# Moving half of a router and its scatters into the next batch of a fused two-layer attention and FFN kernel

## The edit

The router's last two comparisons, its ranks, weights, positions and slots move from the end of batch b to the start of batch b + 1, ahead of the gate product there; its first three operations move behind the hidden products. `positions` writes in another PSUM bank. The eight scatters are issued as 4, 2 and 2, around the residual and the first hidden chunks, with the indices read from `slots_all`; a copy of the slots falls away. The last step of both layer norms moves from VectorE to GpSimd (except for batch 0, and the last rows of the second norm). Two row buffers, `xn1_even` and `xn1_odd`, alternate.

```diff
@@ -453,6 +454,8 @@
                 after(pe, y0_sb, 4 * b + g)
+                if g == 0 and b >= 2:
+                    pe.wait_ge(slot_sb, b)
                 o = [six[h * VW:(h + 1) * VW, 4, 0:T] for h in range(GH)]
...
@@ -570,7 +574,6 @@
                 pe.wait_ge(qA_sb, 2 * b + 1)
-                after(pe, slot_sb, b)
                 keys(b, 1)
...
@@ -581,6 +584,8 @@
                 values(b)
+                if b >= 2:
+                    positions(t - 1, six[:, 4, :])
                 if not first:
...
@@ -641,10 +646,10 @@
                 up(b, 7)
-                heads_back(b, 3)
                 pe.wait_ge(hid_sb, 8 * b + 7)
...
                     norm_T0(b + 1)
+                heads_back(b, 3)
                 down(b, 5)
...
@@ -652,9 +657,7 @@
                     keys(b + 1, 0)
-                if not first:
-                    if not final:
-                        pe.wait_ge(qA_sb, 2 * b + 3)
+                if final:
                     positions(t, banks[1][:, :])
...
@@ -1234,8 +1237,8 @@
                 dve.wait_ge(rs_sem, b + 1)
-                if xn is xn1:
-                    after(dve, cells_sent, 16 * TT * TOPK * b)
+                if xn is xn1_odd:
+                    dve.wait_ge(cells_sent[1], 16 * TT * TOPK * (b // 2))
                 for t in range(TT):
...
@@ -1319,25 +1322,26 @@
-            def router(b, part, bank=banks[1], last=False):
-
-                n = [(0, 5, 8, 15)[part]]
+            def router(b, part, bank=banks[1]):
+
+                n = [(0, 5, 8, 15, 3)[part]]
...
                     ins.then_inc(route, 1)
-                    dve.wait_ge(route, 19 * b + n[0])
+                    dve.wait_ge(route, ROUTE * b + n[0])
                 four, kths = [P, TT, NE, NE], [P, TT, TOPK, NE]
+                other, own = r_sc[:].unsqueeze(2).to_broadcast(four), r_sc[:].unsqueeze(3).to_broadcast(four)
                 if part == 0:
...
                                                   op0=ALU.mult, op1=ALU.add))
-                    other, own = r_sc[:].unsqueeze(2).to_broadcast(four), r_sc[:].unsqueeze(3).to_broadcast(four)
                     link(dve.tensor_tensor(out=r_ge[:], in0=other, in1=own, op=ALU.is_ge))
...
                                            op=ALU.mult))
+                if part == 4:
                     link(dve.tensor_tensor(out=r_gt[:], in0=other, in1=own, op=ALU.is_gt))
...
@@ -1366,8 +1370,6 @@
                     link(dve.tensor_reduce(out=r_slot4[:], in_=r_tmp[:], axis=AX.X, op=ALU.add))
-                    if not last:
-                        link(dve.tensor_copy(slots_cur[:], r_slot4[:]))
                     dve.tensor_copy(slots_all[:, bass.ds(TT * b, TT), :], r_slot4[:]).then_inc(slots_sb, 1)
...
@@ -1394,6 +1396,12 @@
+            def rest_of_router(b, bank):
+                router(b, 4)
+                router(b, 1)
+                router(b, 2)
+                router(b, 3, bank)
+
             def batch(b, first, final):
...
@@ -1413,6 +1421,9 @@
                     out_T(t)
+                if b >= 2:
+                    rest_of_router(t - 1, six[:, 4, :])
+                if not first:
                     gate_s(t, banks[0][:, :])
...
@@ -1432,8 +1443,6 @@
                     hadamard_lo()
-                if not first:
-                    normalise(t, xn1, mv1, rs1, rs1_sb, xn1_sb)
                 maxima(b, 2)
...
@@ -1443,26 +1452,21 @@
                 hidden(b, 4)
-                if not final:
-                    normalise(b + 1, xn0, mv0, rs0, rs0_sb, xn0_sb)
                 maxima(b, 3)
...
                 heads_out(b, 2)
-                if not first:
-                    router(t, 0)
                 hidden(b, 6)
...
                 if not first:
-                    router(t, 1)
-                    router(t, 2)
+                    router(t, 0)
                 if not final:
                     keys(b + 1, 0)
-                if not first:
-                    router(t, 3)
+                if final:
+                    rest_of_router(t, banks[1])
...
@@ -1720,6 +1725,12 @@
+            def normalise(b, xn, mv, rs, rs_sem, xn_sem):
+                pool.wait_ge(rs_sem, b + 1)
+                for t in range(TT):
+                    pool.tensor_scalar(out=xn[:, t, :], in0=xs_all[:, 2 * b + t, :], scalar1=mv[:, t, 0:1],
+                                       scalar2=rs[:, t:t + 1], op0=ALU.subtract, op1=ALU.mult).then_inc(xn_sem, 1)
+
             pool.wait_ge(pow_made, 4)
...
@@ -1736,33 +1747,39 @@
-            def send_rows(b, xn, slots):
+            def send_rows(b, first, count):
...
                 pool.wait_ge(slots_sb, b + 1)
-                for tt in range(TT):
-                    for k in range(TOPK):
-                        pool.indirect_dma_start(
-                            out=rows_dram, out_offset=bass.IndirectOffsetOnAxis(ap=slots[:, tt, k:k + 1], axis=0),
-                            in_=xn[:, tt, :], in_offset=None, bounds_check=CELLS * P - 1, oob_is_err=False)\
-                            .then_inc(cells_sent, 16)
-
-            def batch(b, first, final, send=True):
+                for n in range(first, first + count):
+                    tt, k = n // TOPK, n % TOPK
+                    pool.indirect_dma_start(
+                        out=rows_dram,
+                        out_offset=bass.IndirectOffsetOnAxis(ap=slots_all[:, TT * b + tt, k:k + 1], axis=0),
+                        in_=(xn1_even, xn1_odd)[b % 2][:, tt, :], in_offset=None, bounds_check=CELLS * P - 1,
+                        oob_is_err=False).then_inc(cells_sent[b % 2], 16)
+
+            def batch(b, first, final):
                 t = b - 1
-                if not first:
-                    pool.wait_ge(rs0_sb, b + 1)
-                if not first and send:
-                    send_rows(t - 1, xn1, slots_cur)
+                if b >= 2:
+                    send_rows(t - 1, 0, 4)
                 if not first:
                     residual(t)
+                if b >= 2:
+                    send_rows(t - 1, 4, 2)
                 hidden_lo(b, 0)
-                hidden_lo(b, 1)
                 if not first:
                     inverse_root(t, ve1, rs1, ve1_sb, rs1_sb)
+                    after(pool, cells_sent[t % 2], 16 * TT * TOPK * (t // 2))
+                    normalise(t, (xn1_even, xn1_odd)[t % 2], mv1, rs1, rs1_sb, xn1_sb)
+                hidden_lo(b, 1)
+                if b >= 2:
+                    send_rows(t - 1, 6, 2)
                 hidden_lo(b, 2)
-                hidden_lo(b, 3)
                 if not final:
                     inverse_root(b + 1, ve0, rs0, ve0_sb, rs0_sb)
+                    normalise(b + 1, xn0, mv0, rs0, rs0_sb, xn0_sb)
+                hidden_lo(b, 3)
                 for j in range(4, NJ):
...
@@ -1782,15 +1799,15 @@
             pool.wait_ge(rope_made, 6)
-            batch(1, False, False, False)
+            batch(1, False, False)
             for b in range(2, NB - 1):
...
             inverse_root(t, ve1, rs1, ve1_sb, rs1_sb)
-            send_rows(t - 1, xn1, slots_cur)
-            send_rows(t, xn1_last, slots_all[:, TT * t:TT * t + TT, :])
+            send_rows(t - 1, 0, TT * TOPK)
+            send_rows(t, 0, TT * TOPK)
...
```

More of the change, by code:

```diff
@@ L51 @@
 PACK = 4
+ROUTE = 18
 UNIT0 = GROUP * (NG1 - 1)
@@ L80, in build @@
         slots_all, prob_all = sb("slots_all", [P, NT, TOPK], I32), sb("prob_all", [P, NT, TOPK])
-        slots_cur = sb("slots_cur", [P, TT, TOPK], I32)
         tile_cell, tile_pack = sb("tile_cell", [P, NG1 * GROUP], I32), sb("tile_pack", [P, NG1 * GROUP // PACK], I32)
@@ L128, in build @@
         waited = sa("waited", [P, 1])
-        xn1, xn1_last = sa("xn1", [P, TT, D]), sa("xn1_last", [P, TT, D])
+        xn1_even, xn1_odd = sa("xn1_even", [P, TT, D]), sa("xn1_odd", [P, TT, D])
         gate0 = sa("gate0", [P, TT, D])
@@ L215, in build @@
             "rden0_sb", "y0_sb", "yT0l_sb", "gf_sb", "sgf_sb", "x1_sb", "route", "slot_sb"))
-        zeros_made, cells_cleared, slots_sb, cells_sent = (sem(n) for n in (
-            "zeros_made", "cells_cleared", "slots_sb", "cells_sent"))
+        zeros_made, cells_cleared, slots_sb = (sem(n) for n in ("zeros_made", "cells_cleared", "slots_sb"))
+        cells_sent = [sem("cells_sent_even"), sem("cells_sent_odd")]
         qk1_ps, v1_ps, qT1_ps, kT1_ps, s1_ps, y1_ps, yT1_ps, o1_ps = (sem(n) for n in (
@@ L357, in _ @@
             sp.wait_ge(tables_made, 1)
-            sp.wait_ge(cells_sent, 16 * TT * TOPK * NB)
+            for sent in cells_sent:
+                sp.wait_ge(sent, 16 * TT * TOPK * NB // 2)
             c = cells(0, GROUP)
@@ L480, in down, with norm_T1 @@
                 last.then_inc(down_ps, 1)
-            def norm_T1(b, bank, xn=xn1):
+            def norm_T1(b, bank):
+                xn = (xn1_even, xn1_odd)[b % 2]
                 pe.wait_ge(xn1_sb, 2 * b + 2)
@@ L504, in positions @@
             def positions(b, bank, totals=False):
```

(9 more changed lines are left out.)

## The program it belongs to

```python
xn = layernorm(x)                                  # [8, 256, 256]
s = attention0(xn, W_qkv, W_o)                     # 16 heads of 16, alibi bias, causal
g = silu(fwht(silu(xn @ W1.T) * (xn @ W3.T)) @ W2.T)   # hidden 1024
x = x + s * g
xn = layernorm(x)
s = attention1(xn, wq, wk, wv, wo)                 # 16 heads of 128, rmsnorm, rope, softcap
# routed FFN of the second block
scores = sigmoid(xn @ gate_w.T) + gate_b           # 16 experts
weights, indices = top_k(scores, 4); weights /= weights.sum(-1)
shared_out = silu(xn @ w1s) * (xn @ w3s) @ w2s
h3 = silu((xn @ w1r[e]) * (xn @ w3r[e]))           # every expert e
x = x + s * silu(shared_out + sum(weights[e] * (h3 @ w2r[e])))
```

## The kernel as it stood

| | before |
|---|---|
| median of 3 runs | 1366.03 us (1360.82 to 1368.21) |
| profiled execution, its own time | 1364.2 us |
| span of its trace | 1362.4 us |
| mean granted TensorE clock | 0.975 |
| busy: TensorE, weight loads | 1257.5 us (92%), 1095.7 us (80%) |
| busy: VectorE, ScalarE, GpSimd | 847.7, 596.2, 472.7 us |
| first block, batch by batch | 51.5 us a batch, of which TensorE busy 47.7 to 50.0 us |
| chain that ended last | PE 82%, DVE 8%, issue 4%, ACT 3%, another core or an unknown queue 2% |

### Profiler output for the unedited kernel

How to read it: one execution, slowest core, us unless ns; L and a number is a source line. 1 busy time by engine, 2 the same in 40 slices (tenths; PEclk the granted TensorE clock), 3 DMA queues, 4 the chain that set the end, 5 groups by cost and what they waited for, 6 DMA issues and landing times.

```text
span 1362.4 us, 25374 instructions
## 1 busy us (share of the span) xinstructions
PE 1257.5 (92%) x9326; PEld 1095.7 (80%) x9326; DVE 847.7 (62%) x1733; ACT 596.2 (44%) x1351; POOL 472.7 (35%) x488
## 2 busy tenths in 40 slices
PE   5699989999988879999988899999999999999996
PEld 4588878778777757777767888899999999998995
DVE  4647567557556654434447777776666767676785
ACT  3333323323323335555544444445454545555552
POOL 0112332332431220000028787644434344434442
PEclk9799999989999989999999999999999999999998
DMA  5754224234100953333331221100000000000000
GB/s 203 280 194 152 104 103 151 78 129 148 47 33 27 346 188 105 105 103 103 109 121 53 67 65 47 63 1 32 1 1 32 1 32 1 1 1 1 1 32 32
DMA packets 63674, 112.20 MB, mean 82 GB/s; under 512 B 6977, under 2 KB 36033, under 8 KB 62017
## 3 DMA queue, kind: packets, MB, share of 16 engines
q1 hardware_dynamic: 57408, 93.79, 19.6%
q0 software_dynamic: 6144, 16.79, 3.7%
HBM read 49.86 MB, written 60.69 MB: 81 GB/s over the span
## 4 chain that ended last, share of the span: by engine, by line
PE 82%; DVE 8%; issue 4%; ACT 3%; another core or an unknown queue 2%; DMA 1%; POOL 0%; SPq 0%; ACTq 0%; DVEq 0%; POOLq 0%
PE bank L703 7%; PE six L720 6%; PE six L817 5%; PE bank L779 4%; PE bank L781 4%; PE bank L780 4%; PE bank L390 4%; PE bank L391 3%; PE bank L392 3%; PE bank L854 2%; PE bank L853 2%; PE bank L852 2%; PE bank L791 2%; PE six L831 2%; PE bank L792 2%
## 5 line engine op out<-in xcount | busy, mean ns | idle before, releaser
L1799 POOL TENSOR_TENSOR rstd<-msq,half_pow 128x8 f32<-128x8 f32 x64 | 105.4, 1647 | 156.6 <-DVE msq L1610 156.2
L1128 ACT ACTIVATE pT<-six,rstd 128x256 f32<-128x256 f32 x128 | 60.7, 475 | 215.3 <-PE six L818 212.9
L1736 POOL TENSOR_TENSOR hid_l<-hid,hid_h 128x256 fp32r<-128x256 f32 x64 | 48.0, 750 | 241.2 <-ACT hid_h L950 241.2
L1811 POOL TENSOR_TENSOR pT<-pT,tri_mul 128x512 f32<-128x512 f32 x64 | 84.3, 1316 | 129.1 <-ACT pT L1174 129.1
L1212 DVE TENSOR_TENSOR yT1l<-six,yT1h 128x512 fp32r<-128x512 f32 x64 | 44.3, 692 | 135.5 <-ACT yT1h L1179 135.5
L1603 DVE TENSOR_TENSOR sq<-xs 128x512 f32<-128x512 f32 x128 | 104.2, 814 | 17.2 <-ACT xs L1147 17.2
L703 PE MATMUL bank<-experts,xT 128*128 x316 | 109.5, 469 | 0.8 <-ACT xT L1072 0.8
L779 PE MATMUL bank<-bw_h,xT1h 128*128 128x512 f32 x256 | 106.2, 415 | 0.7 <-issue 0.7
L781 PE MATMUL bank<-bw_l,xT1h 128*128 128x512 f32 x256 | 100.5, 392 | 0.0
L780 PE MATMUL bank<-bw_h,xT1l 128*128 128x512 f32 x256 | 100.1, 391 | 0.0
L817 PE MATMUL six<-qT,kT 128*128 128x256 f32 x256 | 79.3, 392 | 19.0 <-issue 15.6
(11 more groups left out here) (282 smaller groups left out, 3926.7 us busy)
## 6 DMA issues: line engine op xcount, KB each, us to landing
cells_scratch<-zeros SPq DMA_DIRECT2D x8, 4352.0 KB, 14.8
xg<-cells_scratch SPq DMA_DIRECT2D x79, 128.0 KB, 2.0
cells_scratch<-y SPq DMA_DIRECT2D x79, 128.0 KB, 1.7
experts<-pack_experts_dram SPq DMA_DIRECT2D x16, 608.0 KB
raw<-pack_attn_dram SPq DMA_DIRECT2D x8, 1024.0 KB
raw<-pack_w_dram SPq DMA_DIRECT2D x2, 1024.0 KB
xT_scratch<-xT1h_c SPq DMA_DIRECT2D x8, 256.0 KB, 2.1
xT_scratch<-xT1l_c SPq DMA_DIRECT2D x8, 256.0 KB, 2.7
```

Source lines behind the costliest of these rows:

```text
L1799: pool.tensor_tensor(out=rstd[:, r, :], in0=msq[:, r, :], in1=half_pow[:], op=ALU.pow).then_inc(rstd_sb, 1)
```

## A guess before measuring

TensorE was taken as the bound, busy about 48 us of each 51.5 us first-attention batch. Savings of 4 and 1.3 us less 1 and 3, plus a little for clock, made 8 to 12 us in all: 1357 us, range 1338 to 1375.

## Measured

The kernel now needs 0.75% more time.

| | before | after |
|---|---|---|
| median, 14 runs each | 1363.19 us (1360.36 to 1369.58) | 1374.39 us (1371.50 to 1377.08) |
| ratio to before | | 1.0075, 95% interval 1.0063 to 1.0087 |
| span of the profiled execution | 1362.4 us | 1373.2 us |
| mean granted TensorE clock | 0.975 | 0.970 |

A forecast was written before the change was run, and what follows sets the result against it.

The forecast's parts named there:

- The hole at each batch's start: First attention, batches from the second on: the burst of eight scatters makes signals late; cutting it saves about 4 us a batch.
- TensorE waits about 1 us for the router's marks: At a batch's start, with the router's rest ahead of the gate product: TensorE waits about 1 us before making positions.
- GpSimd makes the first hid_l: Behind six scatters, the first hid_l ends some 1.5 us later; TensorE waits about 3 us at the first down product.
- 1.3 us a batch are saved at the end, by two holes: At a batch's end, moving the router's first half behind hidden products and xT0l removes holes of 0.76 and 0.52 us.
- The sum: Per batch: 4 us saved less 1 and 3, 1.3 saved at the end, a little for full clock: 1.3 to 1.8 us.
- 1.3 us saved at the end in each of seven batches: The saving at a batch's end, about 1.3 us, was claimed for each of seven batches.
- The normalisations on GpSimd are off the path: Layer-norm steps moved to GpSimd: claimed to be off the path, with no cost given.
- The way to the other side: Scatters spread into the batch's denser middle make signals late there, plus the hid_l wait: about 3 us a batch, 1384 us.

## Review

### Why the prediction was wrong

The prediction was 1357 us, 6 us faster than the kernel before was in the end; measured were 1374.39 us, 11 us slower, ratio 1.0075 (1.0063 to 1.0087). That 1374 us still lies inside the range of 1338 to 1375 us is the width of the range. The change cuts a row of eight scatters into 4, 2 and 2, moves half of the router (VectorE) from a batch's end to the next one's start, and gives GpSimd the normalisations. The prediction's steps:

- *The hole at each batch's start comes from the row of eight scatters, costs about 4 us, and goes when the row is cut up.* Right. The waits for late signals vanished, and with them the 2.4 us wait of TensorE and the slow clock behind it, so that TensorE stood 3.07 us ahead at the same point in spite of the new wait for the marks. The kernel before with its row cut into four and four, and nothing else changed, stood 4.1 us ahead there and took 1345.36 us, ratio 0.9866 (0.9849 to 0.9882); the changed kernel with all eight in one row further on had late signals again and took 1372.84 us.
- *TensorE waits about 1 us for the router's marks before it can count positions.* Right: 0.7 us of wait, the groups behind it 0.9 to 1.0 us later.
- *GpSimd makes the first hid_l (the low part of a hidden chunk, which the down product needs) 1.5 us later, and the first down product waits about 3 us for it.* Right: 1.3 us later and 3.11 us of wait in batch 4, 19.0 us in six batches. The first down product stood 0.19 us later than before in batch 4, 0.12 us on average of batches 2 to 6, so the whole gain of the batch's start was already paid back there.
- *1.3 us a batch are saved at the end, by two holes.* Right in size: 1.22 us in batch 4, and batch 1, which sends nothing, is 1.2 us shorter. But only the first hole (0.76 us) went; the second is still 0.46 us, for 0.52 us.
- *The sum: "4 us saved less 1 and 3 at the start, 1.3 us saved at the end, plus a little for the full clock".* This is the step that failed: it left out the slow clock behind the new wait and had the clock as a small gain. After 3.1 us of idle time in batch 4 TensorE ran about 6 us at a granted clock of 0.50, and 2.83 us more than before passed between the first and the second down product; so it was in two batches, and in the four others it was about 3.4 us of slow clock and 1.60 us, 12.1 us in all. Putting the first hid_l ahead of two of the scatters shortened the wait to 0.59 us, brought the clock to 1.00 through the whole batch, and gave 2.52 us for the wait and another 2.75 us for the clock in batch 4, 1.5 us in batch 3. On average of batches 2 to 6 the start gave 3.06 us, the wait for hid_l took 3.18, the slow clock 2.10 and the end gave 1.15: a batch is 1.07 us longer. Without the slow clock it would have been 1.0 us shorter, near the 1.3 us of the sum.
- *"1.3 us saved at the end in each of seven batches."* For the last batch this missed that there is no next batch to hide the router in. All of its parts now stand behind the last hidden products, and TensorE waited 4.97 us for the marks (1.0 us before). The last batch became 4.8 us longer, 1.7 us of it by its second down product and 3.1 us behind that; with its first five router operations alone put back the kernel took 1370.58 us, and that batch 3.0 us less.
- *The normalisations on GpSimd are off the path.* Right for the changed kernel, where no matmul of batches 2 to 7 waited for them, though they are dearer there (1220 ns each, against 406 ns on VectorE). They came to the path once the first wait was shortened: then the second hid_l, which stands behind 2.4 us of normalisation and two scatters, let TensorE wait 1.24 us.

The way to the other side that the prediction named, late signals in the denser middle of the batch, did not happen: rows of four, two and two made none there.

The main cause of the measured outcome, outright: six scatters of about 1.3 us each, ahead of the first hid_l of a batch and starting only when the moved router is done, make TensorE wait 19.0 us in six batches, and the half clock that follows costs another 12.1 us; together that is more than the cut row and the moved router gave. With two of those six scatters behind the hid_l the kernel took 1358.97 us, ratio 0.9958 (0.9941 to 0.9974), 15.4 us less. The exposed router of the last batch adds 3 to 4 us. The page of the Trainium skill titled "TensorE: Matmul & The Clock Gate" (section "HAM oscillation — how this bites in real kernels") counts the penalty as the time at the low clock times one half; for the about 6 us and 3.4 us here that is an estimate of 3.0 and 1.7 us, and the trace shows 2.83 and 1.60 us: they agree.

What stays open: why a row of eight scatters delays TensorE and a row of four does not, and why the same wait is followed by 6 us at the low clock in two batches and 3.4 us in four. For the first, instructions that arrive late, held back by the row, were thought of. In batch 4 of the kernel before, one packet of an instruction queue falls in the first half of the row (239 to 240 us), and another in the row of the kernel with the late row (266 to 267 us), but a packet falls in the first row of four of the four-and-four kernel too, where the exponentials started only about 1 us later. And in batch 6 of the kernel before no such packet falls in the row at all (340 to 350 us; the nearest are at 336 and 353 us), yet the exponentials waited 4.03 us. So a packet in the row is not needed for late signals; one held back until the row ends would look the same, and nothing here tells these apart.

### What to carry to other kernels

Price a wait of TensorE twice: its own length, and the stretch at half clock that can follow it (here behind 3.1 us of waiting, not behind 0.6 or 1.2 us). Where a change trades one hole for another of the same length, look at which of them lets the clock fall for longer, and at what stands behind. When work moves into the next iteration, write out the last iteration and each in-order queue by hand: here the queue of GpSimd had six scatters ahead of a 0.7 us subtraction, and the last batch had no next one.

### What the runs showed of the hardware that was not expected

- While GpSimd issued eight indirect scatters of 128 rows in one row (0.97 us each, 0.31 us between them), TensorE's results reached ScalarE and VectorE late, from 5 to 7 us into the row to a little behind its end: ScalarE's exponentials waited 4.0 to 4.7 us in five batches instead of about 1 us, VectorE's gate product 7.1 to 7.2 us in six instead of 3.3 us. Four in a row did not, beyond about 1 us. Cutting eight into four and four was worth 19 us of 1364.
- TensorE's clock was granted at 0.50 (1.2 of 2.4 GHz) behind an idle time of 3.11 us and on average at 0.58 behind one of 2.38 us; behind waits of 0.59 and 1.24 us it stayed at 1.00. The low clock behind the same 3.11 us lasted about 3.4 us in one batch and about 6 us in the next.
- The same 128x256 subtract-and-multiply took 1220 ns on GpSimd and 406 ns on VectorE.
